# PV behind the next scores, two tables loaded early, a projection moved, the gate's logits copied first

## The diff under test

At the head of ACT's program and ahead of the attention's first wait there is an activation of one column, whose function needs the table of the root, or of the exponential. The first half of the second pair's K projection stands between the second and third scores of the attention rather than in step 1. Half 0 of each group's product with V follows the next step's scores; the context's high and low parts are taken one step later. In the first gate ACT copies the logits ahead of the bias `b2`, and the bias's low part, taken by DVE, stands behind the routing; in both gates no weights are split between the routing's last matmul and the indices.

```diff
--- before.py
+++ after.py
@@ -718,6 +718,8 @@
             copy(WH[:, slot, :], RAW[:, raw, :], w_hi)
 
 
+        act.wait_ge(setup, 4)
+        act.activation(rden[:, 0:1], ones16[:, 0:1], ACT.Sqrt)
         for u in range(3):
             w_hi_of(u, 0, u, u)
         root(0)
@@ -855,23 +857,23 @@
                 act.wait_ge(B["y_ps"], NT * KT)
             for e in range(3):
                 w2_hi(e)
-            if which == 0:
-                act.wait_ge(M["b2_in"], 16 * 6)
-                copy(gate_stack[64:STACK, :], b2[64:STACK, :, :].rearrange("p m d -> p (m d)"), M["b2_hi"])
-                copy(b2r[0:64, :, :], b2[0:64, :, :], M["b2_hi"])
             for half in range(2):
                 act.wait_ge(M["lg_ps"], 2 * which + half + 1)
                 copy(gatesT[:, half * HALF:(half + 1) * HALF], PS[0:2 * NEXP, 4 + half, :], M["gt"])
             if which == 0:
                 act.wait_ge(M["gate_dve"], 5)
                 act.activation(prob[:, :, :], prob[:, :, :], ACT.Exp).then_inc(M["g_exp"], 1)
-            for e in range(3, 6):
+            for e in range(3, NEXP - 2 * which):
                 w2_hi(e)
+            if which == 0:
+                act.wait_ge(M["b2_in"], 16 * 6)
+                copy(gate_stack[64:STACK, :], b2[64:STACK, :, :].rearrange("p m d -> p (m d)"), M["b2_hi"])
+                copy(b2r[0:64, :, :], b2[0:64, :, :], M["b2_hi"])
             act.wait_ge(M["gt_ps"], 2 * which + 2)
             if which == 0:
                 act.wait_ge(M["gs_lo"], 1)
             copy(gate_stack[:, :], PS[0:STACK, 4:6, :].rearrange("p a b -> p (a b)"), M["gs_hi"])
-            for e in range(6, NEXP):
+            for e in range(NEXP - 2 * which, NEXP):
                 w2_hi(e)
 
             first, n = which * BLOCKS[0], BLOCKS[which]
@@ -1016,6 +1018,7 @@
         q_hi(0, 1, 4)
         v_copy(0, 1, 1)
         v_hi(0, 1, 3)
+        act.activation(rden[:, 0:1], ones16[:, 0:1], ACT.Exp)
         act.wait_ge(B["x_saved"], 64)
         head_exp(0)
         head_exp(1)
@@ -1025,7 +1028,7 @@
                 if i + 2 < 2 * NT * KT:
                     head_exp(i + 2)
                 head_hi(i)
-                if m % 4 == 0 and i:
+                if m % 4 == 1 and i > 1:
                     context_hi(i // 4 - 1)
                 if hp + 1 < KT:
                     if m in (1, 3):
@@ -1319,7 +1322,7 @@
 
         def moe(turn, which, acc):
             transposed(turn, LTH, LTL)
-            weights_lo(which, 2 + which)
+            weights_lo(which, 3)
             v.wait_ge(M["gt_ps"], 2 * which + 1)
             steps = [STEPS[0] * which]
 
@@ -1387,11 +1390,7 @@
             v.wait_ge(M["zeroed"], which + 2)
             v.wait_ge(M["gate_dve"], steps[0])
             v.tensor_copy(gates3[:, :, :, 0:NEXP], gates[:, :, :].unsqueeze(2).to_broadcast([P, NT, 3, NEXP])).then_inc(M["gates"], 1)
-            if which == 0:
-                v.wait_ge(M["b2_hi"], 2)
-                v.tensor_tensor(b2r[64:STACK, :, :].rearrange("p m d -> p (m d)"), b2[64:STACK, :, :].rearrange("p m d -> p (m d)"),
-                                f(gate_stack[64:STACK, :]), ALU.subtract).then_inc(M["gs_lo"], 1)
-            else:
+            if which:
                 weights_lo(which, 1)
 
             def step(ins):
@@ -1434,7 +1433,6 @@
             step(v.tensor_reduce(out=expert_f[:, 0:nb], in_=past[:, 0:nb, :], axis=X_AXIS, op=ALU.add))
             v.tensor_scalar(expert_i[:, 0:nb], expert_f[:, 0:nb], NEXP - 1.0, None, ALU.min).then_inc(M["routed"], 1)
 
-            weights_lo(which, 1)
             v.wait_ge(M["route_ps"], 2 * which + 2)
             slot = PS[:, 3, 0:nb]
             own(v.scalar_tensor_tensor(out=slot_f[:, 0, 0:nb], in0=slot, scalar=0.0, in1=spare1[:, 0:nb],
@@ -1450,9 +1448,14 @@
             v.scalar_tensor_tensor(out=scatter_i[:, 0:nb], in0=slot, scalar=-1.0, in1=slot_f[:, 0, 0:nb],
                                    op0=ALU.add, op1=ALU.add).then_inc(M["routed"], 1)
 
+            if which == 0:
+                v.wait_ge(M["b2_hi"], 2)
+                v.tensor_tensor(b2r[64:STACK, :, :].rearrange("p m d -> p (m d)"), b2[64:STACK, :, :].rearrange("p m d -> p (m d)"),
+                                f(gate_stack[64:STACK, :]), ALU.subtract).then_inc(M["gs_lo"], 1)
+                weights_lo(which, 3)
             v.wait_ge(M["gs_hi"], which + 1)
             lo(gate_stack[32:64, :], PS[32:64, 4:6, :].rearrange("p a b -> p (a b)"), gate_stack[32:64, :], M["gs_lo"])
-            weights_lo(which, 3 + which)
+            weights_lo(which, (1, 5)[which])
 
             def gathered_lo(b):
                 g = base + b
@@ -1727,6 +1730,8 @@
                 if i + 2 < 2 * NT * KT:
                     denominator(i + 2)
                 head_lo(i)
+                if m % 4 == 1 and i > 1:
+                    context_lo(i // 4 - 1)
                 if hp and m in (0, 2, 4, 6, 8):
                     output(hp - 1, 3 + m // 2)
                 if not hp and 2 <= m < 10:
@@ -1740,8 +1745,6 @@
                         q_lo(hp + 1, m // 8)
                     if m in (10, 11):
                         v_lo(hp + 1, m - 10)
-                if m % 4 == 0 and i:
-                    context_lo(i // 4 - 1)
         for t in range(3):
             norm_stats(4, t, XN[:, t, :])
         context_lo(4 * KT - 1)
@@ -2174,6 +2177,8 @@
         head_scores(0)
         pe.wait_ge(B["v_lo"], 2)
         head_scores(1)
+        pe.wait_ge(B["k_lo"], 4)
+        project_k(1, 0)
         head_scores(2)
 
         def bank7(hp, m):
@@ -2199,7 +2204,7 @@
                 else:
                     pe.wait_ge(B["yfree"], NT * hp + (12, 14, 15).index(m))
                 output(hp, (12, 14, 15).index(m))
-            elif more and m in (1, 3):
+            elif more and m in (1, 3) and hp + m > 1:
                 if hp:
                     pe.wait_ge(B["yfree"], old + 4 + m // 2)
                 elif m == 3:
@@ -2233,12 +2238,13 @@
                 i = 2 * NT * hp + m
                 if i + 3 < 2 * NT * KT:
                     head_scores(i + 3)
+                if m % 4 == 0 and i:
+                    head_values(i // 4 - 1, 0)
                 head_transposes(i)
                 if m % 4 == 0 and i:
                     head_values(i // 4 - 1, 1)
                 bank7(hp, m)
-                if m % 4 == 3:
-                    head_values(i // 4, 0)
+        head_values(4 * KT - 1, 0)
         head_values(4 * KT - 1, 1)
         pe.wait_ge(B["yfree"], NT * (KT - 1) + 3)
         for t in range(3, NT):
```

## What the kernel has to compute

```python
x = x + _L0_gnn_ref(_layernorm(x), edge_index, ...)
x = x + _L0_ffn_ref(_layernorm(x)[None], ...)[0]      # gate_logits, softmax, top 2, experts, + b2
x = x + _L1_gnn_ref(_layernorm(x), ...)
x = x + _L1_ffn_ref(_layernorm(x)[None], ...)[0]

# in _L1_ffn_ref
scores = jnp.einsum('bqhd,bkhd->bhqk', q, k) / sqrt(dh)
attn = jax.nn.softmax(scores, axis=-1)
ctx = jnp.einsum('bhqk,bkhd->bqhd', attn, v).reshape(B, S, D)
sa = ctx @ Wo + bo
x = _layernorm(x + sa, g1, beta1)
logits = t @ Wg + bg                                  # then argmax, experts, layernorm
```

## The kernel as it stood

| what | value |
|---|---|
| time, median of three runs | 1001.41 us (997.55 to 1002.61) |
| the profiled execution's own time | 996.78 us |
| its span | 995.0 us |
| busy, share of the span | PE 83%, DVE 74%, ACT 49%, POOL 36% |
| the chain that ended last | PE 55%, DVE 31%, ACT 5%, issue 5%, DMA 3% |
| mean granted TensorE clock | 0.941 of full speed |
| heads' scores, first to the last transposes | 561.7 to 852.6 us |
| a projection of 12 matmuls on the chain | 2.74 to 2.99 us |
| the same step (neg_max on the chain) of one pair and the next | 579.84, 654.26, 728.37 us |
| a group of the last pair (APL on the chain) | 802.12, 818.62, 835.36 us |
| a step's scores, then its transposes | start at 755.61 and 756.54 us |
| a context's parts (L1007, L1700, L1702) | 0.68 us on ACT, 0.74 and 0.69 us on DVE |
| ACT's load of the root's table | starts at 13.42 us, 1.28 us |

### One profiled run, no edit

One profiled execution on the slowest core, in us unless ns is written; L12 is line 12 of the kernel. 1 busy time (PEld: TensorE's weight loads), 2 busy tenths in 40 slices (PEclk: granted clock), 3 DMA queues, 4 the chain that ended last, 5 costly groups with the idle time before them and its releaser, 6 DMA issues.

```text
span 995.0 us, 13430 instructions
## 1 busy us (share of the span) xinstructions
PE 825.0 (83%) x4363; PEld 649.5 (65%) x4363; DVE 734.5 (74%) x1475; ACT 491.5 (49%) x890; POOL 356.9 (36%) x242
## 2 busy tenths in 40 slices
PE   2999999988738996799999798999999977566980
PEld 2777785367517885688888676677777755345760
DVE  7989988977985555983228588787787786897648
ACT  3267776446354554323032466566566565553440
POOL 2000000000204553033441466866866767504430
PEclk9999999999867999799999899999999999867995
DMA  5110000082433446341113300200100410462334
GB/s 164 34 33 1 1 1 1 1 296 82 149 113 106 140 151 250 136 124 59 53 43 117 85 1 22 54 12 22 33 1 22 135 57 1 151 261 85 127 124 162
DMA packets 56018, 84.78 MB, mean 85 GB/s; under 512 B 9056, under 2 KB 31840, under 8 KB 55568
## 3 DMA queue, kind: packets, MB, share of 16 engines
q1 hardware_dynamic: 49872, 64.01, 19.6%
q0 software_dynamic: 6080, 19.93, 5.8%
HBM read 57.18 MB, written 22.54 MB: 80 GB/s over the span
## 4 chain that ended last, share of the span: by engine, by line
PE 55%; DVE 31%; ACT 5%; issue 5%; DMA 3%; SPq 1%; POOL 0%; DVEq 0%; POOLq 0%; ACTq 0%
PE PS L340 37%; DVE neg_max L1683 4%; DVE APL L1051 3%; PE PS L2131 3%; PE PS L2146 3%; PE PS L2120 3%; PE PS L2145 2%; DVE late_columns L1247 2%; PE PS L1802 2%; PE PS L1969 2%; DVE stats L1059 1%; DVE early_columns L1247 1%; DMA YT<-expert_rows 1%; DVE XN L1757 1%; DVE XN L1708 1%
## 5 line engine op out<-in xcount | busy, mean ns | idle before, releaser
L671 POOL TENSOR_SCALAR AP__209<-AP__209,rden 128x1024 f32<-128x1024 f32 x64 | 182.0, 2848 | 84.7 <-DVE rden L1688 83.8
L703 ACT ACTIVATE APH<-PS 128x512 fp32r<-128x512 f32 x128 | 71.9, 598 | 68.0 <-PE PS L2131 43.6
L1683 DVE TENSOR_REDUCE neg_max<-PS 128x1 f32<-128x1024 f32 x64 | 78.2, 1223 | 34.4 <-PE PS L2120 33.5
L1051 DVE TENSOR_TENSOR APL<-PS,APH 128x512 fp32r<-128x512 f32 x128 | 83.0, 679 | 24.1 <-ACT APH L703 24.0
L639 POOL MEMSET b<- 72x1024 f32 x1 | 1.0, 952 | 231.7 <-DVE neg_max L1265 231.7
L340 PE MATMUL PS<-XTH,WH 128*128 128x512 f32 x224 | 79.5, 401 | 4.9 <-DVE XTL L1051 3.7
L2131 PE MATMUL PS<-ident,AP__209 128*128 128x128 f32 x512 | 71.0, 280 | 12.4 <-DVE APL L1051 12.3
L2131 PEld LDWEIGHTS PS<-ident,AP__209 128*128 128x128 f32 x512 | 59.3, 143 | 28.8 <-issue 17.5
L340 PE MATMUL PS<-XTL,WH 128*128 128x512 f32 x224 | 77.0, 390 | 0.0
L340 PE MATMUL PS<-XTH,WL 128*128 128x512 f32 x224 | 76.9, 390 | 0.0
L990 ACT ACTIVATE AP__209<-PS,neg_max 128x1024 f32<-128x1024 f32 x64 | 71.5, 1117 | 9.0 <-DVE neg_max L1683 8.3
(11 more groups left out here) (326 smaller groups left out, 2305.7 us busy)
## 6 DMA issues: line engine op xcount, KB each, us to landing
YT<-expert_rows SPq DMA_DIRECT2D x12, 512.0 KB, 7.3
counts<-CT SPq DMA_DIRECT2D x8, 512.0 KB, 4.8
W1R<-in_L_ffn_w SPq DMA_DIRECT2D x8, 512.0 KB, 5.0
W2R<-in_L_ffn_w SPq DMA_DIRECT2D x8, 512.0 KB, 5.4
normalised<-XN SPq DMA_DIRECT2D x2, 2048.0 KB, 7.5
CG<-counts SPq DMA_DIRECT2D x8, 512.0 KB, 3.6
RAW<-in_L_gnn_W SPq DMA_DIRECT2D x16, 256.0 KB, 2.7
W1R<-in_L_ffn_W SPq DMA_DIRECT2D x8, 512.0 KB, 7.9
```

Of the source, the lines that this page charges most:

```text
L671: gp.tensor_scalar(AP_[:, i % 4, :], AP_[:, i % 4, :], rden[:, i % 4:i % 4 + 1], None, ALU.mult).then_inc(B["norm"], 1)
L703: act.activation(dst, src, Copy, **kw).then_inc(s, 1)
L1051: v.tensor_tensor(dst, src, f(hi), ALU.subtract).then_inc(s, 1)
L1683: v.tensor_reduce(out=neg_max[:, i % 4:i % 4 + 1], in_=banks(2 * (i % 2)), axis=X_AXIS, op=ALU.max, negate=True).then_inc(B["mx"], 1)
```

## Timing with the edit

Faster: a run takes 1.5% less time than it did.

The changed kernel takes 986.46 us (median of four runs, 982.94 to 987.85) where the kernel before takes 1002.01 us in the same session. The ratio is 0.985, with a 95% interval of 0.9826 to 0.9873, so the change saves 15.0 us (12.7 to 17.4). The two profiled spans differ by less, 995.0 and 984.8 us.

A forecast was written before the change was run, and what follows sets the result against it. PE was taken to bound the heads' attention, with stalls at group boundaries, and ACT's copies and DVE's small steps the gates. Terms of 12, 3, 2.5, 0.5 and 0.5 us sum to 18.5, about 983 us; forecast 984, range 975 to 994.

The forecast's parts named there:

- the reordering: Attention: next scores ahead of half 0 of each product with V, context's parts a step later; put at 12 us saved.
- The entry: Attention's start: early table load of 1.28 us and a projection filling PE's 2.51 us wait; put at 3 us.
- The sum of 18.5 us: Whole kernel: attention 12 us, entry 3, first gate 2.5, second gate 0.5 and root's table 0.5.
- The product with V: Attention: next scores, about 0.9 us, fill some 8 of PE's 11.1 us waiting for low parts; DVE's maxima start sooner.
- the 1 to 2 us that were forecast: Attention's last pair, where no projection covers the boundary: each group, 16.6 us before, to take 1 to 2 us less.
- strongest way to slower: Three pairs with projections: context's parts, about 2.1 us at 12 boundaries, compete with bank 7; cost 25 us, giving 1008 us.
- The gates: Both gates: logits copied sooner, bias and weights out of the indices' way; 2.5 us first gate, 0.5 us second.
- The first gate: First gate: DVE's idle 3.13 us before the first gate step filled; only removed idle time counted, 2.5 us.
- The second gate: Second gate: put at 0.5 us saved.
- The root's table: Kernel's start: loading the root's table early on ACT was put at 0.5 us saved.

## Looking back

### Why the prediction was right, and which of its terms were not

**Main cause.** The attention goes through 64 steps, 16 for each of four pairs of heads, and four steps make a group with one product with V; each operand's high part is copied by ACT and its low part subtracted by DVE. The change took the kernel from 1002.01 to 986.46 us, 15.0 us less by the ratio. The new order in the attention, the reordering (the first half of each product with V behind the next scores, the context's high and low parts one step later) is most of that: alone it ran at 0.9879 of the time before, 12.1 us less. The entry alone (the exponential's table loaded early, half a projection put into PE's first wait) saved 2.3 us (ratio 0.9977), the two gates alone (logits copied ahead of the bias, bias and weights split behind the indices) 2.9 us (0.9971). These add up to 17.3 us, more than the whole change's 15.0 (12.7 to 17.4), but within its interval.

**The forecast as a whole.** 984 us were forecast with a range of 975 to 994, and 986.46 were measured. The direction held, and so did the reordering as by far the largest part. The sum of 18.5 us forecast was too large: it lies outside the measured 12.7 to 17.4. The reordering's term agrees with its measured 12.1 us by luck: 12 us were forecast for it, all for the product with V, which alone gave 5.3, and the rest came from the context's move, which had been put at no gain at all.

**The product with V: mechanism right, the term too large for it.** The forecast said that the next scores fill PE's wait for DVE's low parts, some 8 us of 11.1. The wait fell from 11.1 to 2.7 us, by 8.4, as forecast. Part of that did not become time. A pair of heads with projections took 74.1 us before and 72.2 after, 1.9 us less, and a group of the last pair took about 15.6 us instead of 16.6 (low parts on the chain at 806.48 and 822.06 us after, 802.12 and 818.62 before), at the lower end of the 1 to 2 us that were forecast. The product's new place alone saved 5.3 us (ratio 0.9947, 0.9927 to 0.9966), not the 12 that were put on the reordering. In the changed kernel DVE's maxima wait 24.5 us less for scores (9.0 for 33.5), but its low parts wait 16.8 us more for ACT's high parts (40.8 for 24.0).

**The context's move: taken for a risk, and it pays.** This is the step of the forecast that failed. It named the later context (the product's high part on ACT and low part on DVE, taken one step later) only as its strongest way to slower, at 25 us, and counted no gain from it. No such cost showed. Moved alone it changes nothing (ratio 1.0005, 0.9991 to 1.0019). On top of the product's new place it saves about 3 to 7 us: the ratio goes from 0.9947 to 0.9879 without the rest of the change, where the intervals do not touch, and from 0.988 to 0.985 with it, where they overlap. In the traces the pairs with projections are equally short with and without it (72.14 and 72.35 us). The gain is in the last pair, where PE is busy for 63 of 85 us in the kernel before, against 69 of 74 in a pair with projections. With the product moved and the context's ACT and DVE work in the old step, PE waits there for low parts ahead of transposes five times, 1.6 us each on average, and its mean granted clock over the last pair is 0.91 (0.90 with the whole of the rest changed); with the context moved it waits eight times, 0.7 us each, and the clock is 0.99 in the reordering alone and 0.96 in the changed kernel. A clock of 1.00 is 2.4 GHz, and what is missing is time at 1.2 GHz.

PE's idle time in the last pair is the same in all four kernels (17.6 and 17.3 us with the context in its old place, 17.7 and 17.6 with it moved); its busy time for the same matmuls is 65.5 and 67.0 us in the first two and 62.1 and 63.3 in the others. So in these profiles the context's move gains by the clock and not by less waiting. The timed runs agree: the whole kernel's mean granted clock averages 0.933 and 0.935 with the context in its old place, and 0.938 in both kernels with it moved. Moving the product, in turn, takes away idle time: the four kernels without that move have 20.7 to 22.1 us of it in the last pair. With the context moved alone PE still waited 11.3 us for low parts ahead of the product with V, 1.8 us at the longest, and its last pair had 0.91; that the move alone is worth nothing fits this. How large the clock's share is stays open, as it scatters: the kernel before had 0.97 over its last pair, and the entry alone and the gates alone, whose code for the last pair is the same, 0.91 and 0.93. The page "TensorE: Matmul & The Clock Gate" of the Trainium skill, section "A second HAM failure mode: psum-queue depth-cycling", tells of another kernel in which PE "micro-idles between MM groups" and its clock swings between the two levels for it. The last pair's 1.6 us waits and 0.91 agree with that, and the kernel before, which kept 0.97 with waits of 1.7 to 1.9 us, does so less.

**The entry: forecast at 3 us, and worth 2.3 (0.2 to 4.3) alone.** The fill went as told: the 1.28 us table load left the path, and the projection ran in PE's 2.51 us of waiting. The scores behind it ran at a granted clock of 1.00 instead of 0.50 (567 to 571 us), which the forecast had not counted. A few steps further on, near 600 us, the clock then fell for a while in two of the three profiled kernels that have the projection there, the entry alone and the changed kernel (0.94 over 583 to 612 us, against 1.00 in the kernel before), and a projection took 3.6 us instead of 2.74. With the entry alone the lead of 3 us at step 8 of the 64 was 1.5 us at step 24. The third, the whole change without the context's move, kept its clock (1.00), and reached step 24 2.5 us sooner than the kernel with only the product moved (101.30 and 103.81 us after the first maximum), so this loss is no fixed price of the projection. The page "ScalarE: Activation LUTs", section "What ACT_TABLE_LOAD costs", of the Trainium skill puts the load itself at about 1283 ns; the trace agrees with 1.28 us.

**The gates: 3 us forecast together, 2.9 measured, but not shared as told.** The first gate was worth more than its 2.5 us in the traces: from its normalised rows to the last expert block the kernel needed 107.98 us before and 103.79 after, 4.2 less. The indices came 3.9 us sooner (24.9 us after the rows instead of 28.9). The first gate step came 1.8 us sooner, so 2.2 us are from the bias and the weights that DVE now splits behind the indices, a part that the forecast had put at nothing, as DVE would lose it again. It did lose some (DVE's weights and biases were on the chain until 303.15 us). Part of the rest is the clock: the second block's matmuls ran at the full clock sooner (0.28 us each at 309.6 us, where the kernel before still had 0.41 at 309.1). In the whole change without the context's move, which has the same gates, the block's first 18 matmuls took 4.09 us instead of 2.83, and the stretch 105.22 us, 2.8 less than before. The second gate gave none of its 0.5 us in the traces (113.14 us before, 113.37 after, in the last mixture; 115.19 with the gates alone).

**The root's table: 0.5 us forecast, not found.** In the changed kernel ACT takes the root of the first layernorm 0.03 us after DVE's variance is written (14.54 and 14.57 us), before it was 0.52 us (14.20 and 14.72). That 0.5 us did not reach the normalised rows, which start 1.66 us after the variance, before it was 1.65 (16.20 and 15.85 us): a small DVE step in between took 0.70 us instead of 0.22. No run has the early load by itself, and the cause of the slower step stays open.

### What to carry to other kernels

A product that waits for another engine's last piece goes behind independent work that PE has ready; count on less than the wait that disappears, since here, with the product moved alone, 9.0 us of PE's waits (11.1 to 2.1) and 26.6 of DVE's (33.5 to 6.9) became 5.3 us of time. When one wait is gone, look for what stands next at the same place: the context's move alone was worth nothing, and with the product moved it was worth about 3 to 7 us. Where PE has little work, waits of the same sum can cost less when they are short: with 17.3 to 17.7 us of idle time in the last pair in all four kernels, the two with waits of 0.7 us on average had a granted clock of 0.99 and 0.96, the two with 1.6 us 0.91 and 0.90.

### What the runs showed of the hardware that was not expected

The clock's scatter at the start of the kernel alone is worth microseconds: the same 24 matmuls took 5.75 to 5.77 us in four of the eight profiles and 7.33 to 7.37 in the other four. The kernel before is among the first four. The changed kernel, with its early table load, is among the slow ones, but so are the reordering alone, the entry alone and the gates alone, which start as before, and the whole change without the context's move, which has the early load, is among the fast ones. The stretches, with the clock third from the end; the kernel before:

```profile
24.00:33.00 9.00, 8.40 (x38) 6.80 (x39) 7.25 (x6) 1.64 (x2) 0.00 (x0) 1.00 0.10 29
```

and the reordering alone:

```profile
24.00:33.00 9.00, 8.41 (x31) 6.69 (x32) 5.92 (x4) 0.99 (x1) 0.00 (x0) 0.81 0.10 29
```

PE is busy for the same time in both and does less in the second (31 matmuls for 38). The first gate's normalised rows start between 267.28 and 271.42 us over the eight profiles. One profile's span is therefore no measure of a change of this size: the two spans of this case differ by 10.2 us, the timed runs by 15.0.

A wait of 1.6 to 1.9 us of PE in the last pair is sometimes followed by the low clock and sometimes not. Eight transposes behind such a wait took 1.16 us in the kernel before (after 1.80, 1.85 and 1.82 us), and 1.83 and 1.62 us in the kernel with only the product moved (after 1.86 and 1.80).
